# A graph network kernel with twenty dense tiles in place of eighteen, and edge packing that runs on into its last stage

## The chip, the cores and the metric

The kernel runs on one core of a Trainium2 chip. The metric is the device time of one execution in microseconds; the figure for a kernel is the median of its runs. A profile holds one execution, and its times count from the first instruction.

## The reference

A graph of 6250 nodes with 128 features and 106250 edges, sorted by their destination `dst`, goes through two parts. What is computed, cut to its core:

```python
h = relu(layernorm(x))
for W, b in ((W1, b1), (W2, b2)):             # two graph convolutions
    h = h @ W                                 # W1 128x256, W2 256x128
    h = segment_sum((h * dinv)[src], dst) * dinv + self_loop + b
x = x + h
h = relu(layernorm(x))
C = 0.5 * (cos(edge_weight * pi / 5) + 1) * (edge_weight < 5)
Wf = (silu(edge_attr @ mlp_w1 + mlp_b1) @ mlp_w2 + mlp_b2) * C[:, None]
agg = segment_sum((h @ lin1_w)[src] * Wf, dst) / max(count, 1)
x = x + silu(agg @ lin2_w + lin2_b) @ lin_w + lin_b
```

Edges whose weight is 5 or more have C = 0 and add nothing to the last aggregation; about a quarter of the edges are below, the "active" ones.

## The kernel before

**Stages.** The edges are cut into 208 groups of 512 (four chunks of 128). Pass 1 (`c` = 1 in the code) does the first aggregation and the node work after it, pass 2 (`c` = 2) the second one with the layer norm between the parts, and the last stage (L2306 on) the filter convolution over the active edges, in 54 iterations `h` of 512 packed edges.

**Two ways to aggregate a group.** A gathered group costs POOL four indirect DMAs (`gather`, L1086), each of 128 rows of the node table in HBM, into a ring of four slots; PE sums them into a window of 64 nodes with a one-hot matrix from DVE (`sum_window`, L2097, called "window sum" below), and DVE adds the window to the accumulator (L1632). A dense tile takes seven groups in a row (28 chunks) without any gather: their edges are counted into a 0/1 adjacency matrix of 49 blocks of 128 source nodes by `COLS` destination columns, and PE multiplies the node table, which stands in SBUF as three bf16 parts (`table_parts`), with it: 49 x 3 = 147 matmuls (`multiply`, L2142), whose sum DVE adds to the accumulator (`add_tile`, L1666). Counting a chunk takes one-hots on DVE (`chunk_matrices`, L1634), three matmuls on PE into one of two PSUM banks (`count_chunk`, L2104, which waits until the chunk but one before has been copied out of its bank), and a cast on ACT (`copy_chunk`, L1238) that writes a strip of columns of the adjacency matrix at a column read from a register.

**Kept and late tiles.** Of 18 tiles, 14 are built and multiplied in pass 1, stored to HBM in sevenths (`keep`, L832) and loaded again for pass 2 (`load_tile`, L839). Four (`LATE_TILES`) are only used in pass 2 and are counted there, save the first, which is counted at the end of pass 1. In pass 1 the groups of late tiles are gathered.

**What sets the order.** A plan made before the program is written (`first_pass` L166, `second_pass` L186) gives each pass a list of slots, one for each gathered group: 110 in pass 1 (440 gathers), 82 in pass 2 (328). To each slot it deals the chunks to count, the blocks to multiply, the node updates, the loads and the stores. PE's order within a slot is window sum, two counts, packs, then blocks of product with the other counts between them, then the node updates (L2243 on in `fast_path`). POOL's gather of slot n waits for the window sum of slot n - 4 (L1101). SP's queue holds all loads and stores in program order (L884 on).

**Packing.** So that the last stage reads only active edges, `pack` (L2120) moves the attributes of one group's active edges together: SP loads the attributes (L817), DVE makes a selection matrix (`pack_select`, `edge_fields`), PE multiplies four f32 matmuls, ACT copies two results of 96 columns into `packed_T` (`pack_out`, L1288). After 26 packs a run is turned (`turn_packed`, L2134), read by DVE (`read_packed`) and stored to HBM (`store_packed`, L827). `place_packs` (L211) deals the 208 packs to slots: 136 in pass 1, five between the passes, 67 in pass 2.

**The last stage.** POOL gathers four times for each iteration (216 in all). PE's iteration is the hidden layer of the next iteration (`hidden`, L2284), the filter (`edge_filter`, L2196 and L2200), a part of a node update in most iterations, six unused products that keep PE busy (L2303; 24 before the first filter), and the sum of the last iteration's messages (L2292). DVE multiplies filter and gathered rows (`packed_message`, L1853). The packed attributes come back in six pieces of nine iterations (`load_piece`, L866), two of which are loaded at the end of pass 2, into the adjacency buffers.

## Time and profile before

| | us |
|---|---|
| runs | 1391.36, 1393.45, 1388.66 (median 1391.36) |
| span of the profiled execution, first to last instruction | 1389.8 |
| PE busy | 1219.1 (88%) |
| POOL busy | 1037.3 (75%) |
| DVE busy | 921.9 (66%) |
| ACT busy | 575.7 (41%) |

The page gives no time of its own for the profiled execution beside its span of 1389.8 us; the span counts from the first instruction to the last, and what the runs count around it is not in it. Busy time of POOL is the time of its instructions alone, not of the gaps between them. The page's fifth part names groups of instructions by line, so that the 4704 product matmuls are one row (L2156, 535.6 us) and the gathers three (L1086, by the table that they read). Its fourth part, the chain that ended last, has PE with 48%, POOL with 27% and "issue" (no wait that the profile shows) with 10% of the span.

### The profile page before, as it was taken

What the parts mean: (1) busy time and instruction counts of PE and PEld (TensorE: products, weight loads), DVE (VectorE), ACT (ScalarE), POOL (GpSimd) and SP (SyncE); (2) the same over time, 40 slices, a digit from 0 to 9 for tenths busy, and PEclk for the clock granted to TensorE, in tenths of its full rate; (3) what the DMA queues carried; (4) which work ended last, traced back from release to release, by engine and by line L of the source; (5) the groups of instructions that cost most, each with busy time, mean ns of one, the idle gap of its engine ahead of it and who ended that gap; (6) DMA issues with size and microseconds to landing.
All of it is one profiled execution on the core that took longest, in us unless ns stands there. A gap on an engine that the chain in (4) does not pass through costs nothing.

```text
span 1389.8 us, 36571 instructions
## 1 busy us (share of the span) xinstructions
PE 1219.1 (88%) x12470; PEld 1062.8 (76%) x12470; DVE 921.9 (66%) x3242; ACT 575.7 (41%) x1296; POOL 1037.3 (75%) x1041
## 2 busy tenths in 40 slices
PE   5357999999989999995699999999995798999896
PEld 2246888788888888884599999999995466676674
DVE  8886677787867977884255566576555455566564
ACT  6757665675665666752133224223210111222121
POOL 9877777777777777775677777777777477777773
PEclk9955999999999999996699999999997698999997
DMA  5345677677767767777678978978968424544432
GB/s 141 96 128 160 197 213 201 195 216 216 210 192 226 213 199 222 208 234 216 208 206 249 268 216 253 268 199 253 269 176 198 103 65 120 121 102 119 115 99 59
DMA packets 260404, 255.29 MB, mean 184 GB/s; under 512 B 136277, under 2 KB 217866, under 8 KB 259319
## 3 DMA queue, kind: packets, MB, share of 16 engines
q1 hardware_dynamic: 217335, 165.00, 41.2%
q0 software_dynamic: 42880, 87.88, 23.5%
q8 instruction: 105, 1.72, 0.5%
q14 instruction: 84, 0.69, 0.2%
HBM read 182.45 MB, written 70.31 MB: 182 GB/s over the span
## 4 chain that ended last, share of the span: by engine, by line
PE 48%; POOL 27%; issue 10%; ACT 5%; DMA 5%; ACTq 3%; DVE 2%; POOLq 0%; SPq 0%; DVEq 0%
PE ps_product L2156 25%; POOL ring_parts L1086 22%; PE ps_banks L2111 6%; ACT adjacency L1238 4%; PE ps_pack L2129 3%; PE ps_banks L2093 3%; PE ps_pack L2130 2%; ACTq L1275 2%; DMA ring_parts<-node_table,packed_src 2%; DMA ring_parts<-node_table,src_idx 1%; PE ps_banks L2200 1%; PE ps_banks L2292 1%; POOL test_flags L1043 1%; ACT packed_T L1288 1%; DMA edge_in<-in_edge_attr_dram 1%
## 5 line engine op out<-in xcount | busy, mean ns | idle before, releaser
L2156 PE MATMUL ps_product<-adjacency,table_parts 128*128 128x232 bf16 x4704 | 535.6, 265 | 0.6 <-DVE acc L1673 0.6
L1086 POOL DMA_INDIRECT ring_parts<-node_table_parts,src_idx x384 | 393.6, 1025 | 117.0 <-issue 114.3
L1086 POOL DMA_INDIRECT ring_parts<-node_table,src_idx x384 | 380.3, 990 | 132.0 <-issue 117.3
L2156 PEld LDWEIGHTS ps_product<-adjacency,table_parts 128*128 128x128 bf16 x4704 | 456.1, 99 | 8.4 <-DVE acc L1673 1.0
L1238 ACT CAST adjacency<-ps_banks 128x550 f32 x504 | 337.3, 669 | 283.9 <-PE ps_banks L2111 217.7
L1086 POOL DMA_INDIRECT ring_parts<-node_table,packed_src x216 | 206.0, 954 | 81.2 <-issue 64.6
L2111 PE MATMUL ps_banks<-code_onehot,lo_onehot 128*128 128x400 bf16 (+2 forms) x1494 | 219.5, 268 | 17.9 <-ACT adjacency L1238 13.1
L1641 DVE TENSOR_SCALAR code_onehot<-code_iota,code_T 128x600 bf16<-128x600 bf16 x504 | 179.9, 385 | 26.0 <-PE ps_banks L2111 24.8
L2111 PEld LDWEIGHTS ps_banks<-code_onehot,lo_onehot 128*128 128x128 bf16 x1494 | 143.0, 117 | 66.3 <-issue 25.8
L1288 ACT COPY packed_T<-ps_pack 67x96 f32 x416 | 97.9, 235 | 193.8 <-PE ps_pack L2130 152.2
L2129 PE MATMUL ps_pack<-pack_onehot,edge_in 128*67 128x96 f32 x832 | 132.1, 257 | 11.7 <-DMA edge_in<-in_edge_attr_dram 5.9
L2093 PE MATMUL ps_banks<-onehot,ring_parts 128*128 128x64 bf16 x2136 | 94.2, 195 | 49.2 <-issue 18.9
L2093 PEld LDWEIGHTS ps_banks<-onehot,ring_parts 128*128 128x128 bf16 x2136 | 86.4, 99 | 57.2 <-issue 51.0
L1615 DVE TENSOR_TENSOR pack_onehot<-lo_iota,rank 128x384 f32<-128x384 bf16 x208 | 112.1, 552 | 9.3 <-PE ps_pack L2130 8.5
L2130 PE MATMUL ps_pack<-pack_onehot,edge_in 128*67 128x56 f32 x832 | 116.5, 223 | 0.0
L1632 DVE TENSOR_TENSOR acc<-acc,ps_banks 128x64 f32 x192 | 42.4, 221 | 109.9 <-PE ps_banks L2093 62.8
L1853 DVE SCALAR_TENSOR_TENSOR ring_parts<-ps_banks,packed_dst,ring_parts 128x128 f32<-128x128 f32 x216 | 60.8, 344 | 78.9 <-DMA ring_parts<-node_table,packed_src 71.5
L2129 PEld LDWEIGHTS ps_pack<-pack_onehot,edge_in 128*67 128x67 f32 x832 | 90.0, 145 | 12.6 <-issue 6.4
L2130 PEld LDWEIGHTS ps_pack<-pack_onehot,edge_in 128*67 128x67 f32 x832 | 95.6, 144 | 0.0
L1608 DVE TENSOR_TENSOR onehot<-iota_b,rel 128x256 bf16<-128x256 bf16 (+1 forms) x192 | 79.1, 412 | 0.0
L1867 DVE TENSOR_TENSOR acc<-acc,ps_banks 128x64 f32 x216 | 47.6, 220 | 38.0 <-PE ps_banks L2292 15.4
L2292 PE MATMUL ps_banks<-onehot,ring_parts 128*128 128x64 f32 x432 | 58.3, 281 | 14.3 <-DVE ring_parts L1853 14.3
(285 smaller groups left out, 1488.7 us busy)
## 6 DMA issues: line engine op xcount, KB each, us to landing
kept_tiles<-adjacency SPq DMA_DIRECT2D x98, 406.0 KB
adjacency<-kept_tiles SPq DMA_DIRECT2D x98, 406.0 KB
edge_in<-in_edge_attr_dram SPq DMA_DIRECT2D x207, 128.0 KB
packed_attr<-packed_T SPq DMA_DIRECT2D x8, 864.0 KB
adjacency<-packed_attr SPq DMA_DIRECT2D x6, 1152.0 KB, 9.1
ring_parts<-node_table,src_idx POOLq DMA_INDIRECT x384
ring_parts<-node_table_parts,src_idx POOLq DMA_INDIRECT x384
node_table_parts<-table_parts SPq DMA_DIRECT2D x7, 672.0 KB, 3.8
```

The source lines that it names most:

```text
L1086: gps.indirect_dma_start(to, None, rows, bass.IndirectOffsetOnAxis(index, 0)).then_inc(gathered[s], 16)
L1238: nc.scalar.copy(adjacency[:, b, :, bass.ds(at, n)], count_columns(m, 0, n).rearrange("p n b -> p b n")).then_inc(chunk_copied, 1)
L1288: nc.scalar.copy(packed_T[:, run % 2, bass.ds(at[pair], PACK_WINDOW)], packed_columns(batch.index(q), pair)).then_inc(packed_out, 1)
L1608: return vec.tensor_tensor(to, iota[:], of.unsqueeze(2).to_broadcast([P, CHUNKS, WINDOW]), ALU.is_equal)
L1615: vec.tensor_tensor(pack_onehot[:, q % 2, :, :], lo_iota[:, 0:PACK_WINDOW, :].rearrange("p w k -> p k w"), rank[:, q, :].unsqueeze(2).to_b ...
L1641: vec.tensor_scalar(code_onehot[:, m % CODE_SETS, :], code_iota[:], code_T[:].bitcast(F32)[:, at:at + 1], None, ALU.is_equal).then_inc(chu ...
L2093: last = mm(to, ring_parts[:, s, k, part * F:(part + 1) * F], onehot_b[:, half, k, :], start=(k == 0 and part == 0), stop=(k == CHUNKS - 1 ...
L2111: return mm(count_columns(m, at, last - first), left(n), code.rearrange("p (n b) -> p n b", b=HIGH), start=start, stop=stop)
L2129: mm(to, edge_in[:, s, k + 1, :], pack_onehot[:, q % 2, k + 1, :], start=True, stop=False)
L2130: last = mm(to[:, 0:PACK_FIRST], edge_in[:, s, k, :], pack_onehot[:, q % 2, k, 0:PACK_FIRST], start=False, stop=True)
L2156: product = mm(ps_product[:, 0:COLS], table_parts[:, k, part, :], adjacency[:, buffer_of(c, tile), k, :], start=(k == 0 and part == 0), st ...
L2292: last = mm(ps_agg[:, h % 2, k * WINDOW:(k + 1) * WINDOW], ring[:, h % SLOTS, k, :], onehot[:, h % 2, k, :], start=True, stop=True)
```

## The change

The change makes 20 tiles of seven groups, every ten groups from group 8 on, in place of 18 every eleven groups from group 0 on. Fifteen are kept, five are late. The adjacency matrices have 228 columns, of which 224 are multiplied and added; a tile must lie within those, for which POOL tests one more row. Pass 1 has 103 slots (412 gathers), pass 2 has 68 (272), the last stage 54 iterations (216) as before. Pass 1 multiplies 15 tiles in place of 14 and counts 16 tiles' chunks in place of 15; pass 2 multiplies 20 in place of 18 and counts four in place of three, over six slots each in place of twelve, and has 16 or 17 blocks of product in a slot in place of 12 or 13.

The 208 packs are dealt anew: 104 in the slots of pass 1, five between the passes, 58 in pass 2, five between pass 2 and the last stage, and 36 in iterations 1 to 37 of the last stage (none in 11, where the run before is turned; the last run is turned in 38). For that, packs and turns of the last two runs use a bank of `ps_count`, POOL and DVE wait for the runs that an iteration reads (`runs_of`), PE waits for six runs and 344 copies before the last stage, and the pieces of attributes wait until their runs have been stored. The buffers of the last stage's parameters now lie over `table_parts`, so SP loads them after the last product and no longer in the middle of pass 2, and DVE splits the bias just ahead of the last stage. The unused products read `code_onehot`.

The diff, cut to its core:

```diff
-COLS = 232
+COLS = 228
+USED = 224
-TILE_STEP, TILES = 11, 18
-LATE_TILES = (0, 5, 10, 15)
+TILE_FIRST, TILE_STEP, TILES = 8, 10, 20
+LATE_TILES = (0, 4, 8, 12, 16)
-BUILD_SLOTS = 12
+BUILD_SLOTS = 6
-PACK_REST = 12
+PACK_REST = 8
+LAST_STAGE_PACKS = 37
...
     def first_group(tile):
-        return TILE_STEP * tile
+        return TILE_FIRST + TILE_STEP * tile
...
-        update_slots(plan, last_group, add_slots, 1.5, slots - 2)
+        update_slots(plan, last_group, add_slots, 1.2, slots - 2)
...
         slots += [(2, n) for n in range(SLOT_COUNT[2] - PACK_REST)]
+        slots += [(2, SLOT_COUNT[2])] * BETWEEN
+        slots += [(3, h) for h in range(1, LAST_STAGE_PACKS + 1)]
...
+            def wait_runs_stored(run):
+                for b in range(2):
+                    wait(sp, attr_stored[b], 16 * len(range(b, run + 1, 2)))
...
                     wait(sp, hidden_done, PIECE * (i - 1))
+                    wait_runs_stored(min(PT - 1, (i + 1) * PIECE * CHUNKS - 1) // CAP)
...
-                        if c == 2 and n == LAST_PACK_SLOT + 4:
-                            for b in range(2):
-                                sp.wait_ge(attr_stored[b], 16 * SUPERS // 2)
-                            sp.wait_ge(packed_read, SUPERS)
-                            late_params()
                         if c == 2 and n == SLOT_COUNT[2] - REST_SLOTS + 2:
                             sp.wait_ge(part_used[2], PARTS * TILES)
+                            late_params()
                             for i in range(2):
                                 load_piece(i)
...
+                    for q in PLAN[3].attrs.get(h, []):
+                        load_attr(q)
+                    if h in PLAN[3].ends:
+                        store_packed(PLAN[3].ends[h])
...
+            over(tiles_at[:, :, TILE_CHUNKS:TILE_CHUNKS + 1], tiles_at[:, :, 0:1], USED - 1)
...
-                pool.wait_ge(packed_read, SUPERS)
                 for h in range(PG):
                     wait(pool, summed[3], h - SLOTS + 1)
+                    pool.wait_ge(packed_read, runs_of(h))
...
-                to = acc[:, bass.ds(at, COLS)]
-                acc_done(vec.tensor_tensor(to, to, ps_product[:, 0:COLS], ALU.add), tile_added[c], order + 1)
+                to = acc[:, bass.ds(at, USED)]
+                acc_done(vec.tensor_tensor(to, to, ps_product[:, 0:USED], ALU.add), tile_added[c], order + 1)
...
-                dve.wait_ge(late_loaded, LATE)
+                split_bias()
                 for h in range(PG):
+                    if h in PLAN[3].ends:
+                        read_packed(PLAN[3].ends[h])
+                    for q in PLAN[3].packs.get(h + 1, []):
+                        edge_fields(q)
+                    dve.wait_ge(packed_read, runs_of(h))
...
+                    for q in PLAN[3].packs.get(h + 1, []):
+                        pack_select(q)
...
-                    product = mm(ps_product[:, 0:COLS], table_parts[:, k, part, :],
-                                 adjacency[:, buffer_of(c, tile), k, :],
+                    product = mm(ps_product[:, 0:USED], table_parts[:, k, part, :],
+                                 adjacency[:, buffer_of(c, tile), k, 0:USED],
...
-                pe.wait_ge(packed_read, SUPERS)
+                pe.wait_ge(packed_read, EARLY_RUNS)
+                wait(pe, packed_out, PACK_PAIRS * FIRST_LATE_PACK)
...
+                    if h in PLAN[3].ends:
+                        turn_packed(PLAN[3].ends[h])
+                    for q in PLAN[3].packs.get(h, []):
+                        pack(q, [q])
```

The plan moves PE's work in pass 1. In a slot of its middle, behind the window sum, the first two counts and the packs, the engine had this (L2156 are blocks of product, three matmuls each; three rows of L2111 are one chunk's count; `ps_banks` are the counting banks):

```order
L2156 MATMUL ps_product<-adjacency,table_parts 128x232 x6
L2111 MATMUL ps_banks<-code_onehot,lo_onehot 128x8x50
L2111 MATMUL ps_banks<-code_onehot,lo_onehot 128x50
L2111 MATMUL ps_banks<-code_onehot,lo_onehot 128x4x50
L2156 MATMUL ps_product<-adjacency,table_parts 128x232 x6
L2111 MATMUL ps_banks<-code_onehot,lo_onehot 128x8x50
L2111 MATMUL ps_banks<-code_onehot,lo_onehot 128x50
L2111 MATMUL ps_banks<-code_onehot,lo_onehot 128x4x50
L2156 MATMUL ps_product<-adjacency,table_parts 128x232 x9
```

Now, in a slot of the same part of the pass, behind its first two blocks of product:

```order
L2151 MATMUL ps_banks<-code_onehot,lo_onehot 128x8x50
L2151 MATMUL ps_banks<-code_onehot,lo_onehot 128x50
L2151 MATMUL ps_banks<-code_onehot,lo_onehot 128x4x50
L2197 MATMUL ps_product<-adjacency,table_parts 128x224 x6
L2151 MATMUL ps_banks<-code_onehot,lo_onehot 128x8x50
L2151 MATMUL ps_banks<-code_onehot,lo_onehot 128x50
L2151 MATMUL ps_banks<-code_onehot,lo_onehot 128x4x50
L2197 MATMUL ps_product<-adjacency,table_parts 128x224 x6
L2151 MATMUL ps_banks<-code_onehot,lo_onehot 128x8x50
L2151 MATMUL ps_banks<-code_onehot,lo_onehot 128x50
L2151 MATMUL ps_banks<-code_onehot,lo_onehot 128x4x50
L2197 MATMUL ps_product<-adjacency,table_parts 128x224 x9
```

A slot with four chunks has become one with five, and its seven blocks nine: three counts follow one another between blocks of product in place of two.

On SP, near the end of pass 2, the two pieces of packed attributes (L869, now L898) follow the last node rows:

```order
L793 DMA node_table<-row_out 128x128
L801 DMA row_space<-in_x_dram 128x128
L869 DMA adjacency<-packed_attr 64x4608 x2
L810 DMA x_mid<-row_space 128x128
L801 DMA row_space<-in_x_dram 128x128
```

Now the parameters of the last stage stand ahead of them, behind the wait for the last product:

```order
L825 DMA row_space<-in_x_dram 128x128
L808 DMA mlp_w_sb<-in_L_gnn_mlp_w_dram 64x128
L808 DMA mlp_w_sb<-in_L_gnn_mlp_w_dram 128x128
L808 DMA lin_sb<-in_L_gnn_lin_w_dram 128x128 x2
L808 DMA lin_b_all<-in_L_gnn_lin_b_dram 128x128
L808 DMA mlp_b_all<-in_L_gnn_mlp_b_dram 3x128
L810 DMA mlp_b_col<-in_L_gnn_mlp_b_dram 128x1
L810 DMA lin_b_col<-in_L_gnn_lin_b_dram 128x1
L898 DMA adjacency<-packed_attr 64x4608 x2
L834 DMA x_mid<-row_space 128x128
```

Eight small loads have moved from the middle of the pass to the place between the last product and the pieces.

In the last stage PE's iteration, here without a node update, was hidden layer (L2284), bias and filter (L2196, L2200), unused products (L2303), sum (L2292):

```order
L2284 MATMUL ps_pack<-adjacency,mlp_w_sb 128x512
L2196 MATMUL ps_banks<-b_parts,b_ones 128x512
L2200 MATMUL ps_banks<-mlp_w_sb,hidden_T 128x128 x4
L2303 MATMUL ps_banks<-table_parts 128x256 x6
L2292 MATMUL ps_banks<-onehot,ring_parts 128x64 x4
```

Now:

```order
L2329 MATMUL ps_pack<-adjacency,mlp_w_sb 128x512
L2238 MATMUL ps_banks<-b_parts,b_ones 128x512
L2242 MATMUL ps_banks<-mlp_w_sb,hidden_T 128x128 x4
L2349 MATMUL ps_banks<-code_onehot 128x256 x6
L2337 MATMUL ps_banks<-onehot,ring_parts 128x64 x4
L2169 MATMUL ps_banks<-pack_onehot,edge_in 67x96
L2170 MATMUL ps_banks<-pack_onehot,edge_in 67x56
L2169 MATMUL ps_banks<-pack_onehot,edge_in 67x96
L2170 MATMUL ps_banks<-pack_onehot,edge_in 67x56
```

Each of 36 iterations ends with the four matmuls of a pack.

## Rows read from the trace of the kernel before

**Rows 1.** Busy time by stage: stretch, length, then each engine's busy us (instructions), PEclk.

```profile
128.25:632.07 503.82, 474.65 (x5651) 428.74 (x5649) 392.07 (x1328) 321.09 (x673) 388.63 (x379) 0.98 0.71 207
632.07:656.41 24.34, 9.41 (x118) 8.00 (x116) 12.03 (x44) 4.63 (x13) 15.40 (x16) 0.65 1.00 272
681.74:1058.36 376.62, 376.52 (x4565) 366.55 (x4563) 220.43 (x841) 101.75 (x269) 287.01 (x295) 1.00 0.81 230
...
1099.88:1371.43 271.55, 255.04 (x1534) 184.03 (x1532) 156.25 (x607) 52.32 (x97) 205.99 (x216) 0.94 0.43 103
```

**Rows 2.** Waits of POOL over the span: us in total, times, longest.

```profile
POOL ring_parts L1086 <- issue: 296.2, 962, 3.3
```

**Rows 3.** Timeline of POOL, first and last gather of the passes: start, duration us.

```profile
64.69 1.23 POOL L1086 DMA_INDIRECT ring_parts<-node_table,src_idx  x1 [3.32 <-issue]
...
651.10 0.95 POOL L1086 DMA_INDIRECT ring_parts<-node_table_parts,src_idx  x1 [0.30 <-issue]
664.28 0.94 POOL L1086 DMA_INDIRECT ring_parts<-node_table,src_idx  x1 [12.23 <-DMA node_table<-row_space]
...
1083.33 0.94 POOL L1086 DMA_INDIRECT ring_parts<-node_table,src_idx  x1 [0.30 <-issue]
1099.88 0.94 POOL L1086 DMA_INDIRECT ring_parts<-node_table,packed_src  x1 [15.61 <-DMA node_table<-row_out]
...
1370.44 0.99 POOL L1086 DMA_INDIRECT ring_parts<-node_table,packed_src  x1 [0.30 <-issue]
```

**Rows 4.** Timeline of PE in pass 2, parts of two slots.

```profile
807.87 3.73 PE L2156 MATMUL ps_product<-adjacency,table_parts 128*128 128x232 bf16 x36
811.44 0.40 PE L2181 MATMUL ps_node<-lin_sb,row_space 128*128 128x128 f32 x2
811.68 0.51 PE L2093 MATMUL ps_banks<-onehot,ring_parts 128*128 128x64 bf16 x12
812.03 0.36 PE L2129 MATMUL ps_pack<-pack_onehot,edge_in 128*67 128x96 f32 x2
...
812.62 3.73 PE L2156 MATMUL ps_product<-adjacency,table_parts 128*128 128x232 bf16 x36
...
816.76 0.71 PE L2111 MATMUL ps_banks<-code_onehot,lo_onehot 128*128 128x400 bf16 x5
817.31 0.33 PE L2129 MATMUL ps_pack<-pack_onehot,edge_in 128*67 128x96 f32 x2
```

**Rows 5.** Timeline of PE in pass 1, a turn of a packed run.

```profile
223.44 1.82 PE L2138 MATMUL ps_pack<-ident,packed_T 3*128 3x3 f32 x27
...
225.44 0.52 PE L2093 MATMUL ps_banks<-onehot,ring_parts 128*128 128x64 bf16 x12
```

**Rows 6.** Waits of PE in the body of pass 1, 128.25 to 632.07 us.

```profile
PE ps_banks L2111 <- ACT adjacency L1238: 9.5, 27, 0.8
```

**Rows 7.** Busy time in four stretches of five slots with 24 chunks, and their sum.

```profile
388.92:417.63 28.71, 26.47 (x301) 23.88 (x302) 20.11 (x68) 17.61 (x35) 22.00 (x23) 0.94 0.57 164
497.37:524.78 27.41, 26.28 (x312) 23.31 (x313) 21.87 (x75) 18.48 (x37) 21.01 (x22) 1.00 0.61 174
sum 113.01, PE 106.53 PEld 93.39 DVE 81.06 ACT 72.25 POOL 87.01; mean PE 26.63 PEld 23.35 DVE 20.27 ACT 18.06 POOL 21.75
```

**Rows 8.** Timeline of PE in the last stage, from one iteration's unused products to the next.

```profile
1240.39 0.82 PE L2303 MATMUL ps_banks<-table_parts 128*128 128x256 bf16 x6
1241.05 1.00 PE L2292 MATMUL ps_banks<-onehot,ring_parts 128*128 128x64 f32 x8
...
1244.85 0.82 PE L2303 MATMUL ps_banks<-table_parts 128*128 128x256 bf16 x6
```

**Rows 9.** Timeline of PE between the passes (five packs), and at the first filter.

```profile
663.47 0.56 PE L2129 MATMUL ps_pack<-pack_onehot,edge_in 128*67 128x96 f32 x2 [1.65 <-DVE edge_in L1621]
...
672.66 0.41 PE L2130 MATMUL ps_pack<-pack_onehot,edge_in 128*67 128x56 f32 x2
...
1103.83 0.39 PE L2196 MATMUL ps_banks<-b_parts,b_ones 3*128 3x512 bf16 x1
```

146 lines of the change are left out of this document (84 added, 62 removed).

## The prediction

> **What bounds the kernel now.** I read the stage table first (the busy time of each engine in five stretches), then the waits of POOL, then the timelines of POOL and PE. The stage table [rows 1] shows three different limits. In the body of pass 1 (128.25 to 632.07 us) PE is busy 474.65 of 503.82 us and POOL 388.63. In the products of pass 2 (681.74 to 1058.36) PE is busy in all of its 376.62 us. In the last stage POOL issues 216 gathers, PE is busy 255.04 of 271.55 us. POOL's busy time hides that it never pauses: 962 of its idle times are the same "issue" gap, 296.2 us together, 0.31 each [rows 2]. From starts in the timeline [rows 3], one gather costs (651.10 - 64.69) / 439 = 1.336 us in pass 1, (1083.33 - 664.28) / 327 = 1.281 in pass 2 and (1370.44 - 1099.88) / 215 = 1.258 in the last stage, so a slot of four costs 5.34, 5.13 and 5.03 us. So POOL sets the pace of all three stages, with PE close behind in each. Removing gathers pays only as far as PE can follow.
>
> PE's unit costs come from one slot of pass 2 [rows 4]: 36 product matmuls run from 807.87 to the next row at 811.44, 3.57 us, 99.2 ns each; a window sum takes 0.35 us (811.68 to 812.03); a pack 0.59 (812.03 to 812.62); two chunk counts 0.55 (816.76 to 817.31), and I take 0.29 for one, since one of their six records is missing.
>
> **Start.** POOL tests one more row of the tiles, three operations on 20 elements, in front of everything. I take +1 us, between 0 and 2.
>
> **Pass 1.** It drops seven slots, 28 gathers. If POOL stayed the pace this would be -28 x 1.336 = -37 us. PE's work hardly falls. Its body is 94 slots before and 88 after (slots 10 to 97): one more tile, but shorter matmuls, 15 x 147 x 95.9 ns (worked out under pass 2) against 14 x 147 x 99.2, is +7.3; 32 more chunks are +9.3; 28 packs fewer -16.3; six windows fewer -2.1; two turns of a packed run fewer, 2.0 us each (223.44 to 225.44 [rows 5]), -4: together -6. So PE needs 474.65 - 6 = 469 us busy, and its waits for ACT's casts stand at 9.5 us before [rows 6]; of its 29 idle us, most were for gathers or one-hots that a late PE finds ready. With some 15 us of waits left, 484 us come out, 5.5 a slot; POOL's pace would be 88 x 5.34 = 470.
>
> The trace also holds the new mix of a slot already. Of its slots with five chunks, four runs of five slots have 4.8 chunks, 1.2 packs and some 8 blocks of product a slot; the new body has 4.8, 1.2 and 8.4 (shorter ones). The four last 113.01 us together, the dearest 28.71 and the cheapest 27.41 [rows 7], so 5.65 us a slot, while POOL there keeps its own pace: PE falls behind, and the four-chunk slots that follow win it back. After the change nearly no four-chunk slots are left to win it back in. So PE's chain with ACT (count, cast, count into the freed bank) becomes the pace, between 5.34 (POOL) and 5.74 (dearest run); I take 5.57, between 5.5 and 5.65: 88 x 5.57 = 490, 14 less than 504. POOL is then the full ring, some three slots, ahead, and the five light slots at the end, with no count and no product, hardly wait for it: I take 12 us for them in place of 24.3 (632.07 to 656.41 [rows 1]). Pass 1: **-26** (-37 to -11).
>
> **Between pass 1 and pass 2** five packs run on PE in both, and POOL waits for the table in both: nothing.
>
> **Pass 2.** It drops 56 gathers, 72 us of POOL, but PE was at 100% and gets more: products 2646 x 99.2 = 262.5 before, 2940 x 95.9 = 281.9 after, +19.4; 28 more chunks +8.1; 14 windows fewer -4.9; nine packs fewer -5.3; one turn fewer -2: **+15**. The check: the same prices for the work before, with 43 node updates of 0.47 (twice the 0.24 of the two matmuls at 811.44 [rows 4]), give 378, and the stage table has 376.6. The kept tiles' loads (105 sevenths in place of 98) go on at PE's slower pace per tile, and PE waited for none. After the last product come 26 us of gathers (1058.36 to 1083.33) now; after the change POOL is at most four slots ahead, so 12 gathers, 15 us, stay. But the parameters and the two pieces of attributes (1152 KB each), whose loads stand in front of those gathers' landing, leave SP only after the last product, the parameters now too, and one more node sits in the drain. I take -2 of the 10. Pass 2: **+13** (+5 to +20).
>
> The 95.9 ns rest on the trace's own line: window sums of 64 columns take 0.35 us / 12 = 29 ns [rows 4], six unused products of 256 columns 0.66 us, 110 ns [rows 8], and 232 columns 99.2 ns; from 232 to 256 that is 0.45 ns a column, so eight columns are worth 3.3 to 3.6 ns. The Trainium skill (TensorE: Matmul & The Clock Gate, Back-to-back issue gap) speaks against this gain: it says that in a stream of weight loads and matmuls 128 columns take about 81 ns and 512 about 131, which is 0.13 ns a column, so that eight columns would buy 1 ns. By that rule, an estimate, a product would take 98.2 ns and pass 2 be 6.8 us longer than in my sum. The trace does not agree: its 64 columns take 29 ns in the stream.
>
> **Last stage.** Five packs now stand between pass 2 and the first hidden product; between the passes five took 663.47 to 672.66, 9.2 us [rows 9], and the split of the bias, eight small operations of DVE, moves there too. The first filter was at 1103.83 [rows 9], 4 us after POOL's first gather; with 10 or 11 more it will be some 15 us after. POOL may run four iterations, 20 us, ahead, so it loses little: I take 3. Then 36 iterations carry a pack: an iteration with a node update lasts 1244.85 - 1240.39 = 4.46 us [rows 8], with a pack 5.05, which is POOL's 5.03. So PE no longer wins back its delay until iteration 37, and each of the two turns (2 us) may reach POOL. Bounds: 0, if all hides in the ring; +14, if start and both turns come through. I take **+5**.
>
> **Sum.** 1389.8 + 1 - 26 + 13 + 5 = 1382.8, so **1383 us**. The profiled span lies 1.6 us under the median of the three runs, 1391.36; what lies around the span is no more than that, and I add nothing. About 0.3%, 4 us, is what a measurement of this kernel can tell from no change.
>
> **The rivals.**
> *A, slower: the count and cast chain sets pass 1.* The body has 88 slots; at 5.74 (dearest run) they last 505, so pass 1 wins only 11, and the sum is 1398; with the last stage near its bound, 1403. It decides from about 5.67 a slot, where the sum is back at 1391. For it: the mean of the four runs, 5.65, is nearly there. Against: the dearest has a granted clock of 0.94 [rows 7], and all of them hold waits for one-hots that a late PE does not see. Chance 0.24.
> *B: the last stage becomes PE's.* If a pack adds not 0.59 but 1.1 us to an iteration (its wait for ACT or DVE in series), 36 of them give +18: 1396 to 1400. Against: DVE is busy 156 and ACT 52 of 271 us there. Chance 0.10.
> *C, better: POOL still sets pass 1, and the ring hides the packs at the end:* -37 and 0: 1367. For it: PE's 469 us are just under POOL's 470. Chance 0.16.
> *D: the narrower matmul buys nothing.* 3.3 ns x 2940 in pass 2 and x 2205 in pass 1, +10 and +7: 1400. The rows of 64, 232 and 256 columns speak against. Chance 0.04.
>
> **The numbers.** The forecast has 0.46 and reaches from 1375 to 1391 by itself. Faster by over 0.3% (under 1387): most of the forecast and all of C, 0.54. Within: part of the forecast and the near ends of A and B, 0.22. Slower: 0.24. The range goes to C's and A's times: 1364 to 1403.
>
> **What would show it.** Right: mean slot of 5.5 to 5.65 in the body of pass 1, with POOL waiting for PE's sums there; products at 96 ns; 392 us of products in pass 2 with POOL waiting for most of them; filter 0 some 15 us after the first gather of the last stage, and iterations of 5.0 with packs. Wrong: a slot above 5.67, products at 98 or more, iterations above 5.3, or gathers of pass 1 without a pause (then C).

## The result and the profile after

The changed kernel takes 1420.43 us (median; 1416.43 to 1425.82 in four runs), beside 1392.4 for the kernel before on the same chip: the ratio is 1.021, with a 95% interval of 1.0184 to 1.0238. It is slower, where faster was forecast, and lies 17 us above the top of the range. The profiled execution took 1416.43 us with a span of 1414.7, 24.9 over the 1389.8 of the kernel before.

The stages of the changed kernel, with the columns of [rows 1] (stretch, length, busy time of each engine, granted clock, DMA): the body of pass 1 from DVE's add of window 10 to that of window 98, its light slots at the end, the products of pass 2, and the last stage from POOL's first gather to its last.

```profile
129.65:633.64 503.99, 470.98 (x5574) 415.48 (x5572) 382.59 (x1288) 326.65 (x641) 366.98 (x360) 1.00 0.66 198
633.64:646.21 12.57, 5.43 (x58) 4.00 (x56) 8.47 (x37) 0.00 (x0) 4.08 (x4) 0.60 1.10 333
671.06:1069.92 398.86, 395.03 (x4669) 385.18 (x4668) 219.52 (x819) 117.36 (x279) 240.82 (x246) 0.99 0.73 208
1109.35:1392.59 283.24, 277.52 (x1893) 210.40 (x1892) 181.50 (x698) 76.76 (x185) 205.97 (x215) 0.93 0.51 122
```

The body of pass 1 has six slots fewer and is as long as before: 503.99 / 88 = 5.727 us a slot, where the same count (windows 10 to 104) in the kernel before gives 502.72 / 94 = 5.348. Yet PE is busy 471 of its 504 us, close to the 469 that the prediction had. The starts of POOL's first and last gather of each stage, beside [rows 3]:

```profile
64.88 1.23 POOL L1116 DMA_INDIRECT ring_parts<-node_table,src_idx  x1 [3.31 <-issue]
...
638.52 1.02 POOL L1116 DMA_INDIRECT ring_parts<-node_table_parts,src_idx  x1 [0.30 <-issue]
654.99 0.94 POOL L1116 DMA_INDIRECT ring_parts<-node_table,src_idx  x1 [15.45 <-DMA node_table<-row_space]
...
1086.30 0.94 POOL L1116 DMA_INDIRECT ring_parts<-node_table,src_idx  x1 [0.30 <-issue]
1109.35 0.94 POOL L1116 DMA_INDIRECT ring_parts<-node_table,packed_src  x1 [22.11 <-DMA node_table<-row_out]
...
1392.59 0.95 POOL L1116 DMA_INDIRECT ring_parts<-node_table,packed_src  x1 [0.30 <-issue]
```

From the two profiles the difference is cut at the same four points in each: the first product of pass 2, the last product's end, POOL's first gather of the last stage, the end.

| up to | before | after | change | forecast |
|---|---|---|---|---|
| first product of pass 2 (start and pass 1) | 681.74 | 671.06 | -10.7 | +1 - 26 |
| products of pass 2 | 376.6 | 398.9 | +22.2 | +15 |
| from there to the first gather of the last stage | 41.5 | 39.4 | -2.1 | -2 |
| from there to the end | 289.9 | 305.4 | +15.4 | +5 |

So three terms of the sum are off, all to the same side: pass 1 by 14, pass 2 by 7, the last stage by 10; 1382.8 + 32 is the measured span. POOL, which before waited for nothing but table and issue (and for PE 20 times, 0.3 us at most, as long as its issue gap), now waits for PE's sums in two places, L2133 (both passes) and L2337 (last stage):

```profile
POOL ring_parts L1116 <- issue: 263.9, 807, 3.3
POOL ring_parts L1116 <- PE ps_banks L2133: 121.6, 81, 5.6
POOL ring_parts L1116 <- DMA node_table<-row_out: 22.1, 1, 22.1
POOL ring_parts L1116 <- DMA node_table<-row_space: 15.5, 1, 15.5
POOL ring_parts L1116 <- PE ps_banks L2337: 13.3, 7, 4.5
```

And PE in the body of pass 1 waits for ACT's casts, 26.7 us where [rows 6] had 9.5:

```profile
PE ps_banks L2151 <- ACT adjacency L1268: 26.7, 49, 1.7
PE ps_banks L2151 <- DVE code_onehot L1676: 2.0, 4, 0.9
```

The chain that ended last, too, names ACT (ACTq is the sequencer that issues for ACT). Before, ACT had 5% and ACTq 3% of it, and POOL 27%:

```profile
PE 56%; ACT 12%; POOL 11%; issue 8%; ACTq 6%; DMA 3%; DVE 2%; SPq 1%; DVEq 0%; POOLq 0%
```

**Why ACT.** One slot of the changed pass 1 in ACT's timeline, with five casts and one pack (two copies), and under it PE's rows at its start:

```profile
559.97 0.64 ACT L1268 CAST adjacency<-ps_banks 128x550 f32 x1 [1.11 <-PE ps_banks L2151]
560.79 0.65 ACT L1268 CAST adjacency<-ps_banks 128x550 f32 x1 [0.17 <-ACT adjacency L1268]
561.32 0.58 ACT L1318 COPY packed_T<-ps_pack 67x96 f32 x2
561.84 0.65 ACT L1268 CAST adjacency<-ps_banks 128x550 f32 x1
562.66 0.66 ACT L1268 CAST adjacency<-ps_banks 128x550 f32 x1 [0.17 <-ACT adjacency L1268]
563.49 0.76 ACT L1268 CAST adjacency<-ps_banks 128x600 f32 x1 [0.17 <-ACT adjacency L1268]
565.00 0.64 ACT L1268 CAST adjacency<-ps_banks 128x550 f32 x1 [0.75 <-PE ps_banks L2151]
```

```profile
558.39 0.51 PE L2133 MATMUL ps_banks<-onehot,ring_parts 128*128 128x64 bf16 x12
558.74 0.75 PE L2151 MATMUL ps_banks<-code_onehot,lo_onehot 128*128 128x400 bf16 x6
```

The first cast is put down to PE's count, with 1.11 us of idle ahead of it. But PE's six matmuls from 558.74 are two counts, and the first was done at 559.2; ACT began its cast 0.8 us later. What stands there in ACT's program is its two register loads, the columns of the slot's strips (L1254) and the places of its packs (L1305), which this view does not show. The trace has them as instructions of ACT's sequencer. These are the columns' loads in the body of pass 1, before and after, and the places' loads after (shortest, median and longest in ns):

```profile
L1224 ACTq TENSOR_LOAD <-chunk_at x94: 304/324/2095, 135.0 to 631.5; - x94
L1254 ACTq TENSOR_LOAD <-chunk_at x87: 317/1123/4082, 133.7 to 625.0; - x87
L1305 ACTq TENSOR_LOAD <-pack_at x86: 479/488/2347, 129.0 to 630.4; - x86
```

A load starts beside the slot's last cast, and the next cast starts when both loads have ended. Over the slots with five chunks and one pack the idle at the start of a slot is 1.28 us in the mean. A cast then follows the last at 0.82, of which 0.17 is a gap to the cast before. Summed over the body, ACT's casts and copies take 326.6 us, the loads (160.4 us) fill 93.4 us of its idle time, and idle pieces under 0.25 us make 72.8: together 492.8 of 504.0 us, 98%, or 5.60 of the slot's 5.73. In the kernel before the same three are 319.8, 70.9 and 65.2, 455.9 of 502.7 us or 91%. No row of ACT's busy time (327 of 504 us) tells it.

The trace also shows why slots of five chunks are dear. Four columns that begin at a multiple of four in `chunk_at`, the table of the columns, were loaded in 0.31 us (median of 74 loads before; 0.32 for 16 after), four that begin elsewhere in 0.92 (16 after); five took 0.59 us from a multiple of four on and 1.13 from elsewhere (medians of 19 and 51 after). In the kernel before slots of four chunks mostly keep to the multiples; slots of five leave them. No run here tries a plan whose loads all begin at a multiple of four.

### The profile page after: what moved, and what is told of

Its sections match the earlier page's. It is cut to its first block, busy times and chain, and to the rows that moved or that the text cites. A ratio compares the mean times of both kernels' runs of the same rounds, so it can differ in the third digit from the quotient of the medians.

```text
span 1414.7 us, 37436 instructions
## 1 busy us (share of the span) xinstructions
PE 1256.4 (89%) x12825; PEld 1096.2 (77%) x12825; DVE 934.4 (66%) x3275; ACT 615.4 (44%) x1352; POOL 952.0 (67%) x960
## 4 chain that ended last, share of the span: by engine, by line
PE 56%; ACT 12%; POOL 11%; issue 8%; ACTq 6%; DMA 3%; DVE 2%; SPq 1%; DVEq 0%; POOLq 0%
PE ps_product L2197 25%; ACT adjacency L1268 10%; POOL ring_parts L1116 7%; PE ps_banks L2151 7%; PE ps_banks L2242 3%; ACTq L1254 3%; PE ps_pack L2169 3%; PE ps_banks L2337 2%; PE ps_banks L2133 2%; ACTq L1305 2%; PE ps_banks L2349 2%; ACT packed_T L1318 2%; PE ps_product L2329 2%; PE ps_pack L2329 2%; PE ps_pack L2170 2%
## 5 line engine op out<-in xcount | busy, mean ns | idle before, releaser
L2197 PE MATMUL ps_product<-adjacency,table_parts 128*128 128x224 bf16 x5145 | 572.1, 260 | 4.4 <-DVE acc L1708 4.4
L2197 PEld LDWEIGHTS ps_product<-adjacency,table_parts 128*128 128x128 bf16 x5145 | 489.2, 98 | 7.5 <-DVE acc L1708 5.7
L1268 ACT CAST adjacency<-ps_banks 128x550 f32 (+1 forms) x560 | 374.8, 669 | 267.6 <-PE ps_banks L2151 186.0
L1116 POOL DMA_INDIRECT ring_parts<-node_table,src_idx x328 | 324.3, 989 | 201.3 <-issue 96.0
L1116 POOL DMA_INDIRECT ring_parts<-node_table_parts,src_idx x356 | 363.4, 1021 | 136.7 <-issue 104.3
L2151 PE MATMUL ps_banks<-code_onehot,lo_onehot 128*128 128x400 bf16 (+2 forms) x1660 | 245.1, 266 | 35.9 <-ACT adjacency L1268 30.9
L1676 DVE TENSOR_SCALAR code_onehot<-code_iota,code_T 128x600 bf16<-128x600 bf16 x560 | 203.1, 387 | 68.9 <-PE ps_banks L2151 67.3
L2169 PE MATMUL ps_pack<-pack_onehot,edge_in 128*67 128x96 f32 x688 | 112.5, 261 | 16.0 <-ACT packed_T L1318 7.4
L2133 PE MATMUL ps_banks<-onehot,ring_parts 128*128 128x64 bf16 x1884 | 83.5, 196 | 20.2 <-DMA ring_parts<-node_table,src_idx 12.8
L2133 PEld LDWEIGHTS ps_banks<-onehot,ring_parts 128*128 128x128 bf16 x1884 | 77.7, 100 | 24.1 <-issue 22.5
L2169 PEld LDWEIGHTS ps_pack<-pack_onehot,edge_in 128*67 128x67 f32 x688 | 75.8, 148 | 17.7 <-issue 13.0
L1673 DVE TENSOR_TENSOR lo_onehot<-lo_iota,lo_T 128x512 bf16<-128x512 bf16 x140 | 58.8, 420 | 44.9 <-PE ps_banks L2151 44.5
L2170 PEld LDWEIGHTS ps_pack<-pack_onehot,edge_in 128*67 128x67 f32 x688 | 80.7, 147 | 0.0
```

Source lines behind the costliest of these rows:

```text
L1116: gps.indirect_dma_start(to, None, rows, bass.IndirectOffsetOnAxis(index, 0)).then_inc(gathered[s], 16)
L1268: nc.scalar.copy(adjacency[:, b, :, bass.ds(at, n)], count_columns(m, 0, n).rearrange("p n b -> p b n")).then_inc(chunk_copied, 1)
L1676: vec.tensor_scalar(code_onehot[:, m % CODE_SETS, :], code_iota[:], code_T[:].bitcast(F32)[:, at:at + 1], None, ALU.is_equal).then_inc(chu ...
L2133: last = mm(to, ring_parts[:, s, k, part * F:(part + 1) * F], onehot_b[:, half, k, :], start=(k == 0 and part == 0), stop=(k == CHUNKS - 1 ...
L2151: return mm(count_columns(m, at, last - first), left(n), code.rearrange("p (n b) -> p n b", b=HIGH), start=start, stop=stop)
L2169: mm(to, edge_in[:, s, k + 1, :], pack_onehot[:, q % 2, k + 1, :], start=True, stop=False)
```

## The experiments

Theory 1: ACT's serial work, casts and register loads, sets the slot of pass 1. Its rivals: PE's own work, or POOL with the places of the tiles. "The change" below is the changed kernel, 1420.4 us, slot 5.727.

### Pass 1: what sets its slot

**fixed_columns** takes the columns' load away: the strips of pass 1 go to columns 8q, constants of the program, so the adjacency matrix of pass 1 is not that of the graph.

```diff
-counted = list(zip(counted, chunk_columns(counted)))
+counted = list(zip(counted, chunk_columns(counted) if c == 2 else [8 * chunk[2] for chunk in counted]))
```

> The changed kernel, but the strips of pass 1 are written at fixed columns (8 x the chunk's number) and not at columns read into registers: the adjacency matrices of pass 1 and what follows from them are not the graph's. ACT loses one register load a slot in pass 1; its casts and copies, and all work of PE, DVE and POOL, are the same in number. Theory 1 (ACT's chain, its register loads in it, sets the slot of pass 1): ACT's idle time at a slot's start falls by 0.6 to 0.9 us, the mean slot from 5.74 to 5.2 to 5.45 (POOL's pace or near), the time by 22 to 40 us to 1380 to 1398. Rival (DVE's one-hots or the order of PE's queue hold the slot): the slot stays above 5.6, the time within 10 us of the changed kernel.

Measured: 1390.62 us, ratio to the kernel before 0.9977 (0.9959 to 0.9994), so 30 us under the change. The slot is 5.369 us, POOL's pace. ACT's timeline shows what went; two casts in a row are now one group of 1.38 us:

```profile
558.25 1.38 ACT L1268 CAST adjacency<-ps_banks 128x550 bf16<-128x550 f32 x2
559.51 0.59 ACT L1318 COPY packed_T<-ps_pack 67x96 f32 x2
560.00 0.65 ACT L1268 CAST adjacency<-ps_banks 128x550 bf16<-128x550 f32 x1
560.83 0.65 ACT L1268 CAST adjacency<-ps_banks 128x550 bf16<-128x550 f32 x1 [0.18 <-PE ps_banks L2151]
561.70 0.66 ACT L1268 CAST adjacency<-ps_banks 128x550 bf16<-128x550 f32 x1 [0.22 <-PE ps_banks L2151]
563.03 1.38 ACT L1268 CAST adjacency<-ps_banks 128x550 bf16<-128x550 f32 x2 [0.67 <-PE ps_banks L2151]
```

Two things leave ACT with this edit: the load, and the gap of 0.17 between casts whose address is in a register. Idle time of ACT under loads falls from 93.4 to 26.1 us, the short gaps from 72.8 to 52.5. It shows that ACT's chain was the pace; how the gain in the kernel's time divides between the two it does not tell, because POOL now sets the slot.

**fewer_products** leaves out one of the three parts of every product of pass 1 (a third of its product is missing), 71 us of PE. **fixed_fewer** does both.

```diff
-for part in range(3):
+for part in range(c + 1):
```

> The changed kernel with the third of the three parts of each product left out in pass 1 (49 of 147 matmuls of a tile; the first convolution's sums miss the lowest part of the node values). PE loses 15 x 49 x 96 ns = 71 us of work in pass 1, 0.8 us a slot; ACT, DVE and POOL do the same. Theory 1 (ACT's chain sets the slot): the mean slot of the body of pass 1 stays above 5.55 us (5.74 in the changed kernel), the time falls by less than 18 us. Theory 2 (PE's own work sets it): the slot falls to POOL's pace, 5.35, and the time by 30 to 40 us.

> Both at once: fixed columns, and a third of the products of pass 1 left out (neither is the graph's sum any more). With ACT's load gone PE should be next: if the fixed columns alone leave the slot above POOL's 5.35, this run goes to 5.35 or below 5.4 and is 5 to 10 us faster than the fixed columns alone; if POOL sets the slot there already, both runs are within 5 us of each other.

fewer_products: 1427.53 us (1.0241, 1.0213 to 1.0269), slot 5.818, not shorter than the change's. PE's waits for the casts in the body grow to

```profile
PE ps_banks L2151 <- ACT adjacency L1268: 67.6, 139, 2.1
```

so what PE no longer multiplies it waits. The granted clock is lower in this body, 0.97 in place of 1.00: about half clock for some 34 us. PE's work would be up to 17 us shorter at the full clock, an estimate, 0.2 us a slot, and the slot still far from POOL's pace of 5.35. fixed_fewer: 1395.47 us (1.002, 0.9998 to 1.0042), slot 5.398. With ACT's loads gone, PE's work still is not the bound: POOL is. PE's busy sum, on which the prediction had built, is out as the cause.

**one_load** lengthens the load: one reads the columns of two slots (and one the places of two slots' packs).

```diff
-counted = list(zip(counted, chunk_columns(counted)))
+columns = chunk_columns(counted + ahead)
...
+held_columns[n + 1] = columns[len(counted):]
...
```

> The changed kernel, but ACT reads the column registers of two slots in one load, in turn with those of the packs, so that a slot has one register load in place of two. PE, DVE and POOL do the same. Theory 1 (ACT's chain of casts, copies and register loads sets the slot of pass 1): the mean slot of the body of pass 1 falls from 5.74 us by 0.3 to 0.5, to 5.25 to 5.45, and the time falls by 20 to 35 us against the changed kernel, to 1385 to 1400. Theory 2 (PE's own work sets it): the slot stays above 5.6 and the time within 8 us of the changed kernel's 1420.

1458.75 us (1.0494, 1.0462 to 1.0525), slot 6.176: 0.45 us more in every slot, the opposite of what was expected. The body has 88 loads in place of 173, but they last 154.4 us together, hardly less than the 160.4 of the change. The columns' loads are now

```profile
L1254 ACTq TENSOR_LOAD <-chunk_at x45: 776/2031/3194, 132.1 to 656.9; - x45
```

Ten columns take 2.18 us in the median, about as long as two loads of five. With half as many casts to run beside, the loads fill 109.1 us of ACT's idle time, 15.7 more than in the change: halving the number of loads is no way out. The rest of the 40 us that the body grew by is idle time of ACT without a load (40.3 us in pieces of 0.25 or more, 8.8 in the change); that ACT and PE then wait for each other, with two banks between them, is likely but not shown, and the granted clock, 0.97 in place of 1.00, has a part in it. The Trainium skill (Runtime: NRT & Kernel Launch, Instruction fetch mechanics) puts a register load at about 200 ns a register, in bulk too, for loads from HBM. By that rule, an estimate, the 7.1 values of a mean slot of the change (4.8 columns, 2.3 places) cost 1.4 us and ten cost 2.0. The trace, whose loads are from SBUF, has 1.8 us a slot and 2.18, so it agrees within a third; but four columns from a multiple of four on take 0.31 us, where the rule gives 0.8, so the price does not go with the registers alone.

**pack_loads_paired** pairs the loads of the packs' places alone.

```diff
-places = packed_places(packs)
+both = packed_places(packs + ahead)
...
+held[n + 1] = {q: both[q] for q in ahead}
```

> The changed kernel with the places of two slots' packs read by one load, so that every second slot has no such load; the columns stay one load a slot. The result is the same. From the earlier runs a load of two to four values costs ACT about 0.3 to 0.6 us. Theory 1: pass 1 shorter by 8 to 20 us, the time 1400 to 1412. Rival (the price of a load goes with its values, as the one longer load of columns seemed to show): within 6 us of the changed kernel, either side.

1420.5 us (1.0196, 1.0168 to 1.0224), slot 5.744: nothing. A pack has two places, and the trace has 0.48 us for a load of two and 0.89 for one of four (medians), so a pair saves less than 0.1 us.

**loads_between_casts** moves the loads of the next slot between the casts of this one, to hide them behind PE's count; **before_loads_between** does it in the kernel before.

```diff
+if i == 1:
+    places_of[n] = packed_places(packs)
...
+if i == len(counted) - 3:
+    columns_of[n + 1] = chunk_columns(following)
 copy_chunk(b, *chunk, column)
```

> The changed kernel with the same register loads, one of the columns and one of the packs in a slot, at other places of ACT's queue: the columns of the next slot ahead of a slot's last cast, the packs' ahead of its second cast, so that a cast runs while a load is under way. In the changed kernel both stand in a row at the start of a slot and ACT stands idle for 0.8 to 1.1 us there; in the run with one longer load for two slots the idle time was 2.6 us and pass 1 grew by 38 us. Theory 1: idle time at a slot's start falls under 0.5 us, the mean slot to 5.35 to 5.5 us, the time by 18 to 32 us, to 1388 to 1402. Rival (a load stops ACT for the same time wherever it stands): the gaps move into the slot, slot and time stay within 6 us of the changed kernel.

> The same move of the register loads in the kernel before. Theory 1: POOL sets pass 1 there (its gathers wait for PE 3 us in all), so the time stays within 5 us of before. Rival (ACT's chain was part of the pace before, too): faster by 8 us or more.

In the change 1443.26 us (1.0352, 1.0311 to 1.0393), slot 5.955: worse. The loads fill as much of ACT's idle time as in the change (95.0 us, there 93.4), so none of it was hidden, and idle time without a load grew from 8.8 to 28.7 us. ACT's timeline shows the load as a gap wherever it stands:

```profile
406.39 0.72 ACT L1268 CAST adjacency<-ps_banks 128x550 f32 x1 [0.16 <-ACT adjacency L1268]
407.93 0.71 ACT L1268 CAST adjacency<-ps_banks 128x550 f32 x1 [0.81 <-ACT adjacency L1268]
```

In the kernel before the same edit gives 1397.05 us (1.0013, 0.9997 to 1.003), slot 5.319: there POOL sets the slot, and ACT has room. The same move costs nothing before and 23 us after; that is the change of bound in one pair.

### Tiles and columns without the late packing

**tiles_only** keeps the change's tiles and deals no pack behind pass 2; 41 more go into pass 2 as second packs of a slot. **packing_only** is the other half: the tiles and columns of the kernel before, with the change's packing.

```diff
-        slots += [(2, SLOT_COUNT[2])] * BETWEEN
-        slots += [(3, h) for h in range(1, LAST_STAGE_PACKS + 1)]
...
```

```diff
-COLS = 228
-USED = 224
+COLS = 232
+USED = 232
-TILE_FIRST, TILE_STEP, TILES = 8, 10, 20
-LATE_TILES = (0, 4, 8, 12, 16)
+TILE_FIRST, TILE_STEP, TILES = 0, 11, 18
+LATE_TILES = (0, 5, 10, 15)
...
```

> The tiles of the changed kernel with no pack behind pass 2: pass 1 is the changed kernel's slot by slot, the 41 packs that it puts behind pass 2 and into the last stage go into pass 2 as second packs of a slot. Theory: pass 1 the same slot of 5.7 us; pass 2 longer by 41 x 0.58 + 2 x 2.0 = 28 us; last stage shorter by 13 to 16 us against the changed kernel and behind it no five packs; so the time 8 to 16 us above the changed kernel. Rival (the last stage's loss comes from elsewhere than its packs, as the later loads): the last stage stays within 5 us of the changed kernel's 305.

> The tiles of the kernel before (18 of 232 columns) with the new packing: 95 packs in the slots of pass 1 in place of 136, 71 in pass 2 in place of 67, five behind each pass, 32 in the last stage. Theory (POOL sets pass 1 before, so packs taken out of it give nothing; the last stage pays): pass 1 within 4 us of before, pass 2 2 us longer, last stage 10 to 15 us longer, time 1400 to 1408. Rival (packs on PE and ACT were part of the pace of pass 1): pass 1 shorter by 8 us or more and the time within 6 us of before.

tiles_only: 1433.71 us (1.0304, 1.0283 to 1.0324). Slot 5.723, as in the change; products of pass 2 in 422.4 us; last stage, from the first gather on, 297.3 us. packing_only: 1406.58 us (1.0093, 1.0061 to 1.0126). Slot 5.281, and pass 1 ends 7 us earlier than before, where at most 4 were expected; the time from POOL's first to its last gather of the last stage goes from 270.6 to 286.3, with POOL waiting 17.6 us for sums. Neither half pays by itself. The loss of pass 1 belongs to the tiles. Of the last stage's loss only about half goes with the packs: from the first gather to the end packing_only takes 308.2 us, the change 305.3 and tiles_only, with no pack there, still 297.3, where 13 to 16 less than the change were expected and the kernel before has 290.0. Behind the last gather every kernel made from the change takes 21.5 to 23.0 us, with packs or without, in place of 19.4.

**nineteen_tiles** adds a tile where ACT has room: 14 kept tiles, 110 slots and the packs of pass 1 as before; five late tiles, so that only pass 2 has fewer gathers; no pack in the last stage. **narrow_columns** has the change's columns alone, on the 18 tiles of before (and, as in the change, the parameters of the last stage loaded after the last product).

```diff
-TILE_FIRST, TILE_STEP, TILES = 8, 10, 20
+TILE_FIRST, TILE_STEP, TILES = 8, 10, 19
-BUILD_SLOTS = 6
+BUILD_SLOTS = 8
-        slots += [(2, SLOT_COUNT[2])] * BETWEEN
-        slots += [(3, h) for h in range(1, LAST_STAGE_PACKS + 1)]
```

> Edit: 19 tiles (14 kept, five late) in place of 20 (15 kept), columns as in the change, every pack dealt to slots ahead of the last stage. Pass 1 then has the 110 slots, 14 multiplied tiles and the mix of chunks and packs of the kernel before; pass 2 has 75 slots in place of 82 and one more late tile. It asks whether a tile pays where ACT's mix of pass 1 stays as before. My theory (the loss of pass 1 is ACT's chain, which binds only where slots with five chunks stand one behind another): slot of pass 1 5.33 to 5.38 us, no wait of POOL for sums there, first product of pass 2 within 3 us of the kernel before; pass 2 gives up 28 gathers but keeps PE at 100%: products 75 slots, 2793 x 95.8 = 267.6 us against 262.5, 28 more chunks +8, seven windows -2.5: 385 us against 376.6, the tail after it about 2 us shorter, and the last stage, without packs, as before. In all +4 to +8 us against the kernel before: a tile of pass 2 alone buys nothing, because PE sets that pass. Rival 1: the narrower matmuls and seven slots fewer give 5 to 12 us, so the time is 1380 to 1387. Rival 2: pass 1 loses again (slot 5.6 or more), so that it is the tiles' places or the narrower strips and not the mix: 1410 or more.

> Edit: the change's columns alone (228 wide, 224 multiplied and added) on the 18 tiles of the kernel before, with its slots, its deal of packs and none in the last stage; the parameters of the last stage are loaded after the last product, as in the change. Two theories of pass 2. If PE alone sets the products of pass 2, 2646 of them at 95.8 in place of 99.2 ns end 9 us earlier, and the kernel takes 1381 to 1386 us. If POOL paces pass 2 as well (it never pauses there, 327 gathers of 1.281 us each), PE gets idle time for gathers in place of the nine, POOL's first to last gather stays at 419 us within 2, and the kernel takes 1389 to 1395. In pass 1 nothing in either (POOL, slot 5.35).

nineteen_tiles: 1403.88 us (1.0067, 1.0044 to 1.0091). Slot 5.339, as expected: with the mix of before the new tiles' places and the narrow strips cost pass 1 nothing. The products of pass 2 take 392.0 us in place of 376.6, +15 where +8 was expected; so even there a tile loses; two stretches of 3.5 us at half clock, around 750 and 907 us, are some 3 us of the excess. narrow_columns: 1396.61 us (1.0013, 0.9996 to 1.003), no change. Nine us less of products buy nothing on the old slots, because POOL paces pass 2 as well: its first to last gather there takes 420.4 us, against 419.0, and the products last 375.0 us, against 376.6, with PE busy in 371.1 of them. So the two limits of pass 2 lay close together: taking work from PE alone changes nothing, and moving it from POOL to PE costs what is added to PE.

No version that computes the reference beats the kernel before; fixed_columns, which comes to the same time, does not.

### The last stage

The iterations with a pack take 5.0 us, as forecast. The loss stands elsewhere: of POOL's 13.3 us of waits, 2.5 come at iteration 4 (the late start), 9.1 at iterations 15, 16 and 42, four behind the two turns. PE's timeline at the first turn (11):

```profile
1179.42 0.44 PE L2234 MATMUL ps_node<-lin_sb,z_row 128*128 128x128 f32 x2
1179.79 1.82 PE L2179 MATMUL ps_banks<-ident,packed_T 3*128 3x3 f32 x27
1181.48 0.38 PE L2180 MATMUL ps_banks<-packed_T,ones 1*128 1x27 f32 x2
1181.79 1.50 PE L2329 MATMUL ps_pack<-adjacency,mlp_w_sb 64*128 64x512 f32 x2
1183.22 0.60 PE L2238 MATMUL ps_banks<-b_parts,b_ones 3*128 3x512 bf16 x1
1183.75 2.08 PE L2242 MATMUL ps_banks<-mlp_w_sb,hidden_T 128*128 128x128 f32 x8
...
1190.99 2.07 PE L2329 MATMUL ps_product<-adjacency,mlp_w_sb 64*128 64x512 f32 x2
```

The turn itself takes the 2.0 us of [rows 5]. Behind it the same eight filter matmuls last 2.08 us in place of 1.16, and the iteration 9.2 us (1181.79 to 1190.99) in place of 5.0. The windows behind the two turns give the granted clock (the column after the five engines):

```profile
1182.00:1199.00 17.00, 17.00 (x65) 12.40 (x65) 9.05 (x39) 2.58 (x6) 8.18 (x8) 0.51 0.66 150
1325.00:1333.00 8.00, 8.00 (x34) 5.74 (x33) 4.88 (x23) 1.05 (x2) 4.74 (x5) 0.57 0.92 189
```

That is the 1.2 GHz level (0.5 of 2.4) for 17 and 8 us. The kernel before has such stretches too, without any turn or pack, and its POOL waits for PE in that stage three times, 0.3 us each: in the stretch below the clock is 0.69 over 22 us, PE has 2.3 us of idle left and the ring covers the rest.

```profile
1158.00:1180.00 22.00, 19.70 (x87) 14.46 (x86) 9.63 (x38) 2.96 (x6) 16.82 (x18) 0.69 0.59 141
```

Nor do packs and turns bring more of it in all. Counted in steps of 0.5 us between filter 0 and the last gather, the clock is near half for 24 us in the change, 30.5 before and 41 to 47.5 in the three other runs without a pack in that stage (nineteen_tiles, tiles_only, narrow_columns). And a long stretch reaches POOL without packs too: in narrow_columns one of 20 us costs POOL 6.8.

Four experiments ask what a turn does to the clock and whether it can be helped. **warm_turns** puts an unused product of 256 columns behind every second of the 27 transposes of the two late turns, and a wait for DVE ahead of each turn, at which the trace shows no idle time of PE. **read_later** lets DVE read a turned run one iteration later, so that DVE does not stand for PE. **turn_in_three** spreads the first late turn over iterations 11, 12 and 13, nine transposes each. **no_unused_with_packs** drops the six unused products in the 36 iterations with a pack, to give PE its spare time back.

```diff
 turn(bank[:, t * FIELDS:(t + 1) * FIELDS], tile[:, t, :], ident[R:RF, R:RF])
+if between and t % 2:
+    between()
```

```diff
-if h in PLAN[3].ends:
-    read_packed(PLAN[3].ends[h])
+if h - 1 in PLAN[3].ends:
+    read_packed(PLAN[3].ends[h - 1])
```

```diff
-if h in PLAN[3].ends:
+if 11 <= h <= 13:
+    turn_packed(6, range(9 * (h - 11), 9 * (h - 10)))
+elif h in PLAN[3].ends:
```

```diff
-unused_products((h - 1) % 2, KEEP_WARM)
+unused_products((h - 1) % 2, 0 if h in PLAN[3].packs else KEEP_WARM)
```

> The changed kernel with one unused product behind every second of the 27 small transposes of the two turns in the last stage, 13 for each turn, 1.4 us. Theory (the turn leaves TensorE at its lower clock, for 17 us behind the first and 8 us behind the second, and the slow iterations hold up POOL by 9 us): the stretches at half clock behind the turns shrink to under 4 us, POOL's waits behind them from 9 to under 3 us, and the time falls by 5 to 9 us. Rival (POOL is held up because DVE stands at the read of the turned run, 5 us): the clock may stay, but POOL's waits and the time do not move by more than 2 us, or grow by the 3 us added.

> The changed kernel with DVE's reading of the two turned runs one iteration of the last stage later (12 and 39 in place of 11 and 38), so that DVE does not stand for 5 us at PE's turn. Theory (the turns hold up the last stage by PE's lower clock behind them): POOL's waits behind the turns, 9 us, and the time stay within 3 us. Rival (DVE's stand holds PE's next sum): POOL's waits fall under 4 us, the time by 4 to 7 us.

> The changed kernel with the turn of the first late run (27 small transposes, 2.0 us) dealt to iterations 11, 12 and 13 of the last stage, nine each, packs resting in 12 and 13, and the last run turned in 40 in place of 38. Theory (a turn of 27 in a row leaves TensorE at its lower clock for 17 us, which holds up POOL): no half-clock stretch, or one under 4 us, behind iterations 11 to 13, POOL's waits there under 2 us in place of 7, the time 4 to 8 us less. Rival (the lower clock comes from something else in those iterations, as the wait of DVE or the piece's load): the stretch stays, the time within 3 us.

> Edit to the change: in the iterations of the last stage that carry a pack the six unused products are left out (0.66 us of PE in each of 36 iterations). Theory (the packs take the spare time of PE's iteration, so a stretch at half clock can't be won back): with 0.66 us less an iteration has its spare back, POOL's waits in the last stage (11.7 us now) fall under 4, POOL's gathers there take 272 to 277 us in place of 283, and the kernel is 5 to 10 us faster than the change: 1410 to 1415. Rival: without the unused products the clock falls for longer or more often, and the last stage is as long as now or longer: 1420 or more, with more half clock in it than the 25 us between filter 0 and the last gather.

| | us | ratio to before (95%) | waits of POOL for L2337's sums, last stage |
|---|---|---|---|
| the change | 1420.43 | 1.021 (1.0184 to 1.0238) | 13.3 |
| warm_turns | 1427.35 | 1.0248 (1.0219 to 1.0277) | 19.6 |
| read_later | 1420.17 | 1.0177 (1.0143 to 1.0211) | 14.9 |
| turn_in_three | 1420.48 | 1.019 (1.0164 to 1.0215) | 13.9 |
| no_unused_with_packs | 1419.49 | 1.0208 (1.0169 to 1.0247) | 8.2 |

None is measurably faster than the change. With warm_turns the half clock starts inside the turn (its transposes go from 0.28 to 0.37 a pair at 1187.4), so a turn without work in between is not its cause. With turn_in_three it starts after the second third, in 3.8 us for which PE stands idle for DVE, and lasts from about 1195 to 1209. With read_later it lasts 3.5 us behind the first turn and 13.5 from 10 us behind the second; in the seven profiles whose last stage is that of the change it lasts from 7 to 17 us behind either turn, so one profile tells little here. With no_unused_with_packs theory and rival each had a part: POOL's waits fall by 5 us and the last stage is 4 us shorter in its profile, but half clock now fills some 45 us of it in place of 24, and the median does not move. So spare time of PE's iteration covers some of such a stretch, and no run here shows what brings them: they start behind a turn, inside one, in idle time of PE and, in the kernel before, with no turn in that stage at all.

## Why the prediction was wrong

**The step that failed** is the price of a slot in pass 1, "I take 5.57, between 5.5 and 5.65". The body came out at 5.73, and pass 1 at -11 in place of -26. The chain was named (count, cast, count into the freed bank), and rival A gave 5.74 with its turning point at 5.67. But the value was chosen from PE's busy sum plus 15 us of waits, as if ACT were an engine that PE sometimes waits for. PE's sum was right (471 us for 469); the waits were 33 us, 26.7 of them for ACT's casts. The experiments show that ACT's own work is the pace: a third less of products does not shorten the slot (5.82), longer stops of ACT lengthen it (6.18), and without the columns' load POOL's pace is back (5.37). What was not summed is ACT's slot, 5.60 us: casts at 0.82, and register loads that fill 1.06 us of its idle time, which no busy column holds and the waits put down to PE. The dearer load of five columns stood in the trace before, 16 times in the body of pass 1 (1.13 us in the median). The argument against A, that a late PE does not see the waits of the dear stretches in [rows 7], does not hold: it then waits for ACT.

**Start and the light slots** went as told: 64.88 against 64.69, and 12.6 us for the light slots where 12 were taken.

**Pass 2** was +22 and not +15 in its products. A product takes 95.8 ns (36 from 1061.93 to 1065.38), as worked out:

```profile
1061.93 3.62 PE L2197 MATMUL ps_product<-adjacency,table_parts 128*128 128x224 bf16 x36
1065.38 0.40 PE L2222 MATMUL ps_node<-lin_sb,row_space 128*128 128x128 f32 x2
```

Rival D is out. By the spacings that the Trainium skill (TensorE: Matmul & The Clock Gate, Back-to-back issue gap) states for a stream of weight loads and matmuls it would have been 98.2, an estimate. The trace does not agree. The sum lacked 7 us. Of these, 3.8 are waits of PE for DVE's add of a product, of which the kernel before has none there:

```profile
PE ps_product L2197 <- DVE acc L1708: 3.8, 8, 1.7
```

The rest is PE's busy time, 395.0 where the sum gives 391.6; a stretch at half clock around 814 us is part of it. nineteen_tiles missed its expectation in pass 2 by as much, so it is nothing peculiar to the change; how much of it is the clock and how much a unit price that is too low, no run tells.

**The tail** of pass 2 gave the 2 us taken.

**The last stage** was +15 and not +5. Its steps are right up to the turns: filter 0 came 16.4 us after the first gather (1125.77), the late start cost 2.5 us at the ring, an iteration with a pack takes 5.0 us, and rival B's price of 1.1 us a pack is out. The bound of +14 named the right places, the start and both turns, but counted 2 us for a turn. A turn came with 8 or 17 us of half clock behind it, at a place where the packs have taken the spare time. Another 2.7 us lie behind the last gather (22.1 in place of 19.4), which the sum did not have; the runs without packs have them too, and their cause is open.

Two of the misses have one kind: pass 1 and the last stage got work on an engine with little or no spare time left, ACT and PE, and the forecast let part of it hide there. In pass 2 nothing was let hide; there the sum was too small.

## What to carry to other kernels

Before work is moved off the engine that sets the pace, sum the whole chain of every engine that takes part in a slot, issue time, register loads and gaps between its instructions included: ACT was busy for 65% of the changed pass 1 and had 2% of it left. A group of idle time that is put down to an engine whose instruction ended long before is the place to look for it. And where spare time of an engine covers stretches at a lower clock, filling it up can cost more than the work that fills it.

## What the runs showed of the hardware

- A load of registers on ACT starts beside the cast ahead of it and holds up the next one, at the start of a slot and between casts alike. Five columns took 1.13 us in the change (0.59 from a multiple of four on), ten took 2.18 in one_load, four took 0.31 or, off the multiples of four, 0.92; two places took 0.48 and four 0.89.
- Casts whose destination column is in a register follow one another at 0.82 us, with 0.17 between; with a constant column two take 1.38 together.
- In the last stage the granted clock falls to the 1.2 GHz level for 7 to 17 us behind each late turn (in the changed kernel and six runs with the same last stage), in the changed kernel while PE is without idle time; unused products between the transposes did not prevent it. Runs without turns or packs in that stage have more of it (30.5 to 47.5 us, 24 in the change).
